# Graph attention with a routed mixture of experts: the epsilon of the layer norms is added on VectorE instead of POOL

### What is the reference?

```python
def _layernorm(x, axis=-1, eps=1e-05):
    m = jnp.mean(x, axis=axis, keepdims=True)
    v = jnp.var(x, axis=axis, keepdims=True)
    return (x - m) / jnp.sqrt(v + eps)

# x: (64, 128, 128), 64 graphs of 128 nodes; adj: (64, 128, 128)
# attention with 8 heads, scores masked by adj; experts: 16, the top 2 of each node
x = x + attention(_layernorm(x), adj, ...)
x = x + experts(_layernorm(x), gate_w, gate_b, w1, w2, w3)
```

### Which lines change?

VectorE writes var_eps at the end of its step, for POOL's next step, after it has made the two variances; POOL waits for that and takes the power. VectorE waits for the two variances by their semaphores, and for the power that last read the same half of var_eps.

```diff
@@ POOL, step @@
                 if live(t + APPLY) or live(t - 3):
                     b = k % 2
-                    if live(t + APPLY):
-                        wait_apart(pool, s["mv1_done"], t + APPLY + 1)
-                    if live(t - 3):
-                        wait_apart(pool, s["mv2_done"], t - 2)
-                    g_.tensor_scalar(var_eps[:, b, :], mean_var[:, b, :, 1], EPS, None, ALU.add
-                                     ).then_inc(s["eps_done"], 1)
                     wait_apart(pool, s["eps_done"], t + APPLY + 1)
                     g_.tensor_tensor(rstd[:, b, :], var_eps[:, b, :], neg_half[:, :], ALU.pow
                                      ).then_inc(s["rstd_done"], 1)
@@ VectorE, end of step @@
                 if live(t - 4):
                     route_index(t, k % QUAD)
+                if live(t + STATS) or live(t - 2):
+
+                    b = (k + 1) % 2
+                    if live(t + STATS):
+                        wait_apart(dve, s["mv1_done"], t + STATS + 1)
+                    if live(t - 2):
+                        wait_apart(dve, s["mv2_done"], t - 1)
+                    wait(dve, s["rstd_done"], t + STATS - 1)
+                    v.tensor_scalar(var_eps[:, b, :], mean_var[:, b, :, 1], EPS, None, ALU.add
+                                    ).then_inc(s["eps_done"], 1)
```

### Where does the old version spend its time?

How to read it: one execution, slowest core, us unless ns; L and a number is a source line. 1 busy time by engine, 2 the same in 40 slices (tenths; PEclk the granted TensorE clock), 3 DMA queues, 4 the chain that set the end, 5 groups by cost and what they waited for, 6 DMA issues and landing times.

```text
span 675.6 us, 21117 instructions
## 1 busy us (share of the span) xinstructions
PE 575.4 (85%) x4674; PEld 491.2 (73%) x4675; DVE 489.3 (72%) x1789; ACT 445.7 (66%) x1925; POOL 426.2 (63%) x660
## 2 busy tenths in 40 slices
PE   3999899999999999999997309999999999999400
PEld 2888787887887888878885208888888888888300
DVE  3789988997998989988996505666666566666284
ACT  1899788888988988988986104565565565555200
POOL 5323888787787777887886743666566565566400
PEclk9999999999999999999999558999999999999755
DMA  6993000000000000000001033323332322322299
GB/s 166 292 332 110 27 26 26 27 30 26 24 26 29 24 26 24 24 26 24 24 26 37 29 107 80 92 81 85 83 86 77 85 82 75 86 79 64 65 356 331
DMA packets 61957, 55.99 MB, mean 83 GB/s; under 512 B 8607, under 2 KB 53415, under 8 KB 61888
## 3 DMA queue, kind: packets, MB, share of 16 engines
q1 hardware_dynamic: 53184, 38.34, 20.2%
q0 software_dynamic: 8704, 16.93, 7.6%
HBM read 33.00 MB, written 23.28 MB: 83 GB/s over the span
## 4 chain that ended last, share of the span: by engine, by line
PE 62%; issue 12%; POOL 10%; ACT 4%; DMA 4%; SPq 3%; DVE 3%; POOLq 1%; ACTq 0%; DVEq 0%
PE bank L862 10%; PE bank L1029 9%; PE bank L1016 6%; POOL slots L402 6%; PE bank L870 5%; PE bank L1018 5%; PE bank L1021 5%; PE bank L1044 4%; PE bank L883 3%; PE bank L855 3%; PE bank L1037 2%; ACT probs L766 2%; DMA w_sb<-expert_rows 2%; PE bank L952 2%; PE bank L967 1%
## 5 line engine op out<-in xcount | busy, mean ns | idle before, releaser
L459 POOL DMA_INDIRECT expert_rows<-probs,tile_in x144 | 139.7, 970 | 97.6 <-issue 66.2
L766 ACT ACTIVATE probs<-bank,neg_max 128x128 f32<-128x128 f32 x512 | 182.0, 375 | 18.4 <-DVE neg_max L587 17.3
L402 POOL DMA_INDIRECT slots<-rows,slot x128 | 135.5, 1058 | 40.0 <-issue 38.0
L862 PE MATMUL bank<-k_parity,q_pairs 128*128 128x256 f32 x512 | 134.4, 385 | 0.0
L734 DVE TENSOR_TENSOR q_pairs<-q_pairs,bank 128x256 f32<-128x256 f32 x144 | 60.7, 421 | 84.2 <-ACT q_pairs L831 84.2
L831 ACT ACTIVATE q_pairs<-bank 128x256 f32<-128x256 f32 x144 | 55.2, 384 | 86.5 <-PE bank L1021 86.5
L766 ACT ACTIVATION_READ_ACCUMULATOR probs<-bank,neg_max 128x1 f32 x512 | 108.8, 213 | 0.0
L1029 PEld LDWEIGHTS bank<-w_sb,probsT 128*128 128x128 f32 x576 | 85.9, 190 | 12.7 <-issue 0.2
L862 PEld LDWEIGHTS bank<-k_parity,q_pairs 128*128 128x128 f32 x512 | 88.5, 193 | 7.2 <-issue 0.2
L587 DVE TENSOR_REDUCE neg_max<-bank 128x4 f32<-128x512 f32 x128 | 87.4, 683 | 1.8 <-PE bank L862 1.7
L1029 PE MATMUL bank<-w_sb,probsT 128*128 x576 | 87.3, 274 | 0.0
(11 more groups left out here) (132 smaller groups left out, 1243.7 us busy)
## 6 DMA issues: line engine op xcount, KB each, us to landing
tile_in<-slots SPq DMA_DIRECT2D x144, 65.0 KB, 1.9
w_sb<-expert_rows SPq DMA_DIRECT2D x16, 512.0 KB, 6.8
w_sb<-in_L_ffn_w SPq DMA_DIRECT2D x2, 2048.0 KB, 19.2
out<-x_all SPq DMA_DIRECT2D x16, 256.0 KB, 5.8
expert_rows<-probs,tile_in POOLq DMA_INDIRECT x144, 2.3
slots<-rows,slot POOLq DMA_INDIRECT x128, 2.4
slots<-fill SPq DMA_DIRECT2D x17, 65.0 KB, 3.2
adj_all<-in_adj SPq DMA_DIRECT2D x1, 768.0 KB, 8.6
```

What stands on the lines that cost most here:

```text
L402: g_.indirect_dma_start(out=xs, out_offset=bass.IndirectOffsetOnAxis(ap=slot[:, at, u, c:c + 1], axis=0), in_=rows[:, ring, c, :], in_offs ...
L459: g_.indirect_dma_start(out=ys, out_offset=bass.IndirectOffsetOnAxis(ap=tile_in[:, u, D + 1:D + 2].bitcast(I32), axis=0), in_=tile_out[:, ...
L766: ex = a.activation(probs[:, k % 2, head, :], score_bank[2 * (k % 2) + h][:, i * P:(i + 1) * P], ACT.Exp, bias=neg_max[:, k % 2, head:head ...
L862: last = mm(at[:, 2 * j * P:2 * (j + 1) * P], q_pairs[:, k % 2, 2 * h + j, :], k_parity[:, k % 2, :, :].rearrange("p a n -> p (a n)"), sta ...
```

### What were the times without the change?

| | us |
|---|---|
| time, median of 3 runs (677.2 to 677.7) | 677.48 |
| profiled execution, its own time | 677.34 |
| profiled execution, span of the trace | 675.6 |

### What was expected?

The prediction took TensorE, then VectorE, to bound the loop and POOL to pace the last static steps. It summed 677.5 - 3.0 (POOL's addition gone) + 1.3 (VectorE's instruction) = 675.8 us, range 673.2 to 678.6 us.

### Did it help?

Faster: a run takes 0.65% less time than it did.

The changed kernel takes 672.52 us (median of 6 runs, 671.84 to 673.85) against 677.13 us for the kernel before (6 runs); the ratio is 0.9935, 95% interval 0.9923 to 0.9948, so 4.4 us (3.5 to 5.2) are gained. The execution that was profiled, the slowest of the six, took 673.85 us with a span of 672.1 us; the two traces thus differ by 675.6 - 672.1 = 3.5 us.

What follows compares the result with a forecast made beforehand.

Steps and rivals of the forecast that it cites:

- The cause of the gain: Last static steps, from about 330 us: waits run through POOL, so moving its addition saves 0.44 us a step.
- The term for the last steps: Some nine static steps at most where POOL sets the pace: 4.0 us at 0.44 each, counted as 3.0 us gained.
- the uncut count: Last static steps: 9 x 0.44 = 4.0 us gained if POOL sets the pace in all nine.
- the cut one: Last static steps: 3.0 us gained, since TensorE's 5.2 us a step is close behind POOL's 5.4 to 5.9.
- the +1.3 us for VectorE's extra instruction: Whole attention part: 0.12 us a step, mostly hidden before o_T but not in routing steps; 1.3 us lost.
- nothing gained ahead of the last steps: Most loop steps: what POOL loses by adding epsilon is hidden, so no gain was counted there.
- ScalarE's 16 waits for neg_max: Two routing steps of a lap: 16 waits, each 0.12 us longer or slightly less, 1.2 to 1.9 us.
- The rival that put all 70 additions on the path: VectorE second limit in every loop step: 8.4 us lost against 3.0 given back, about 682.9 us; slower by over 0.2%: 0.16.

### Why the predicted gain was too small

**The cause of the gain was forecast, and the runs show it.** The prediction said that in the last written-out steps of the attention part the chain of waits runs through POOL, so that moving the addition off POOL takes it out of the path there. With the change in those steps alone the kernel took 673.67 against 678.04 us, ratio 0.9934, as much as the whole change (0.9935). With the change in place but POOL's addition kept beside it, the kernel was slower than before, ratio 1.0021. The main cause of the gain is POOL's freed time in the steps in which POOL sets the pace: with the change in the last steps alone, the last power comes 3.19 us earlier, 0.40 us for each of eight powers in the mean. The addition (0.22 us) and the wait of the power for it (0.18 us) are gone from between POOL's instructions.

**The term for the last steps was sized too small.** It was counted as 3.0 us, cut down from 9 x 0.44 = 4.0 us because TensorE's pace was thought to be close behind. With the change there alone the measured times give 4.5 us (3.6 to 5.4), and the trace 3.2 us at the last power and 3.7 us over the whole span. By the times the uncut count was nearer, by the last power the cut one, so part of this may be the difference between executions. Step by step the reason for the cut holds and another part was missing. In the first steps the power gained 0.43, 0.34 and 0.20 us; in steps 63 to 65 it gained 0.6 us each, as the scatter behind the power also took 1.03 to 1.05 us instead of 1.19 to 1.21, for which the prediction had no term. (It also put POOL's steps at 5.4 to 5.9 us; from power to power the trace before has 5.4 us three times, then 6.0 and 6.4.)

**The step that failed is the +1.3 us for VectorE's extra instruction, with nothing gained ahead of the last steps.** The prediction held that POOL's addition is hidden in most steps of the loop and counted no gain ahead of the last steps, and that VectorE's extra instruction would lengthen ScalarE's 16 waits for neg_max. With the change everywhere but in the last steps the kernel took 676.86 against 678.04 us, ratio 0.9983 (0.9974 to 0.9993): 1.2 us gained instead of 1.3 us lost. The traces show two things behind that, and a smaller one: while the pipeline fills, VectorE's xn waited for rstd 1.2 us in two waits instead of 2.1.

First, POOL sets the pace in a second stretch that the prediction did not look at. Steps 10 to 17, written out ahead of the loop, carry the same double piece of expert weights to split as steps 58 to 61 behind it. Timeline of POOL before, steps 14 and 15:

```profile
94.24 0.22 POOL L415 TENSOR_SCALAR var_eps<-mean_var 128x2 f32<-128x2 f32 x1
94.64 0.72 POOL L418 TENSOR_TENSOR rstd<-var_eps,neg_half 128x2 f32<-128x2 f32 x1 [0.18 <-POOL var_eps L415]
...
98.93 0.72 POOL L451 TENSOR_TENSOR w_lo<-w_sb,w_hi 128x256 fp32r<-128x256 f32 x1 [0.19 <-POOL w_hi L449]
99.62 0.22 POOL L415 TENSOR_SCALAR var_eps<-mean_var 128x2 f32<-128x2 f32 x1
100.03 0.72 POOL L418 TENSOR_TENSOR rstd<-var_eps,neg_half 128x2 f32<-128x2 f32 x1 [0.18 <-POOL var_eps L415]
```

and after:

```profile
94.93 0.72 POOL L412 TENSOR_TENSOR rstd<-var_eps,neg_half 128x2 f32<-128x2 f32 x1
...
99.24 0.72 POOL L445 TENSOR_TENSOR w_lo<-w_sb,w_hi 128x256 fp32r<-128x256 f32 x1 [0.19 <-POOL w_hi L443]
99.93 0.72 POOL L412 TENSOR_TENSOR rstd<-var_eps,neg_half 128x2 f32<-128x2 f32 x1
```

From power to power POOL took 5.39 us (94.64 to 100.03) and now takes 5.00. From step 14 to step 20 (by the start of ScalarE's copy of recip_T) the changed kernel gains 2.1 us on the kernel before, and so does a kernel in which neither engine adds epsilon. In the kernel before, the chain of waits ran through POOL from 63 to 118 us as well; the prediction named only the stretch from about 330 us.

Second, VectorE's instruction did not cost what was added for it. It mostly delays its successor by about 0.11 us, as forecast (in a third of its executions it runs longer beside POOL, and the delay reaches 0.55 us), but it falls into idle time: from 110 to 350 us the waits before o_T shrank from 13.5 to 5.4 us, and with no addition on either engine they stayed at 14.1. ScalarE's waits for neg_max, which were to grow by 1.2 to 1.9 us, fell from 10.9 to 8.0 us; with no addition they were 10.3, and why they fell is open. A kernel in which nobody adds epsilon was no faster than the changed one (ratio 0.9949, 0.9936 to 0.9963). Only with POOL's addition kept did the two additions together lose 1.4 us. The rival that put all 70 additions on the path, at 8.4 us, is refuted by the same runs.

**What stays open.** Why the last steps alone time as well as the whole, though the rest gives 1.2 us by itself, is not settled; the difference of 1.3 us lies within the three intervals taken together. The trace of the changed kernel shows a loss of 0.46 us from step 58 to 62, and the kernel in which nobody adds loses 0.97 us there, so VectorE's addition, though it took 0.63 us in that routing step, is not what it takes. In both, the chain of waits from 341 to 350 us runs mostly through VectorE's routing step, where it ran through POOL before; that VectorE caps the gain there is likely and was not tried. Nor were steps 10 to 17 changed by themselves: their share is read from the traces, and two executions with the same instructions up to step 57 differ by about 0.5 us.

### What carries over to other kernels?

An engine's slack is a matter of the stage: read the chain of waits over the whole span and mark every stretch in which the engine you relieve has no idle time, as the written-out steps before and behind a loop may carry more work than the loop's. A small instruction on a saturated in-order engine costs its time and the wait of its successor for it (0.22 and 0.18 us here, and in three steps 0.16 us more in the scatter behind), and the same instruction on an engine with idle time in each step can cost nothing. When you test a part of a change, keep the other tiles' addresses, and look at the instruction queue and the lap heads before you believe the time.

### What did the runs show of the hardware?

- **The start of a lap can hold an engine up for 3 us.** With the VectorE addition in the loop alone, its first instruction behind the loop's branch waited up to 3.0 us instead of about 0.4, with 71 packets on the instruction queue instead of 50, and the kernel lost 4.5 us; the changed kernel has the same VectorE instructions in its loop and 50 packets, behind more code. The Trainium skill, "Runtime: NRT & Kernel Launch", section "Instruction fetch mechanics", says that a taken branch whose target lies outside the two pages held must fetch that page first. The trace agrees, by its 3.0 us and 21 packets more; that the code's place decides it is inferred.
- **VectorE's 128x2 addition stretched from 0.17 to 0.63 us** beside POOL's w_lo and ended with it, at 343.74 us against 343.72. All six additions of the changed kernel that started while POOL ran w_lo took 0.38 to 0.63 us and ended 0.02 to 0.03 us behind it; beside POOL's scatters they took from 0.17 to 0.67 us. The Trainium skill, "SBUF — State Buffer", section "Who interferes with whom", says that a VectorE tensor_scalar in a mode with two ports and a POOL instruction exclude each other for a whole instruction; the trace agrees with that beside w_lo, though that the addition runs in such a mode is inferred.
- **Sixteen bytes of address moved 2.8 us.** A spare tile of 16 bytes a partition allocated in front of most others let 138 expert tiles take 212.45 instead of 215.22 us; allocated last, 215.32 us. The other five traces have 215.1 to 215.5 us. Which tile profits was not tried.
- **The granted clock fell in one execution and not in the other.** While VectorE makes no_edge (3.6 us), TensorE is idle for 2.0 us in the kernel before and 2.2 us in the changed kernel. The next four microseconds, busy time of each engine, then clock, DMA share and GB/s, before:

```profile
72.00:76.00 4.00, 3.73 (x38) 3.12 (x39) 4.00 (x18) 3.65 (x19) 3.52 (x5) 1.00 0.11 35
```

and after:

```profile
72.00:76.00 4.00, 4.00 (x31) 3.11 (x30) 3.95 (x15) 3.66 (x19) 3.23 (x5) 0.57 0.10 35
```

A mean of 0.57 is mostly the lower of the two levels (1.2 GHz) instead of 2.4, with 31 matmuls done instead of 38. The changed kernel's lead of about 1 us at step 8 was gone by step 11, while the kernel with the change everywhere but in the last steps showed a low clock there as well (0.70 from 72 to 76 us), and the other five experiments and the kernel before did not. The idle time alone does not decide it: with both engines adding, TensorE was idle for 2.2 us in the same place and the clock stayed at 1.00.
